# Last stage of a graph-attention kernel: order of ScalarE's and TensorE's work, the sign pass moved from VectorE to ScalarE, other load times

**Trace summary.** One profiled execution on the slowest core, in us unless ns is written; L12 is line 12 of the kernel. 1 busy time (PEld: TensorE's weight loads), 2 busy tenths in 40 slices (PEclk: granted clock), 3 DMA queues, 4 the chain that ended last, 5 costly groups with the idle time before them and its releaser, 6 DMA issues. The chain is left out here.

```text
span 1601.7 us, 34459 instructions
## 1 busy us (share of the span) xinstructions
PE 1539.7 (96%) x10250; PEld 1411.0 (88%) x10266; DVE 1373.6 (86%) x4044; ACT 1220.3 (76%) x2399; POOL 877.7 (55%) x724
## 2 busy tenths in 40 slices
PE   7999999999999999999999999999999999887887
PEld 5899999999998999999999989999999999786775
DVE  6899999999888878878787888888888887899997
ACT  4888888788877777777777787777777776687785
POOL 2465646465555545454555545666666666565553
PEclk8999999999999999999999999999999999999999
DMA  7211010110001000000000020010101001122221
GB/s 270 93 33 65 33 65 33 63 35 21 33 8 41 7 13 7 13 7 7 13 7 13 34 73 20 20 39 20 39 20 33 26 20 54 40 79 79 79 66 53
DMA packets 55058, 66.94 MB, mean 42 GB/s; under 512 B 2657, under 2 KB 47201, under 8 KB 54881
## 3 DMA queue, kind: packets, MB, share of 16 engines
q1 hardware_dynamic: 55008, 66.35, 12.8%
HBM read 53.76 MB, written 12.58 MB: 41 GB/s over the span
## 5 line engine op out<-in xcount | busy, mean ns | idle before, releaser
L965 PE MATMUL y_ps<-w_hi,gt_hi 128*128 128x256 f32 x1536 | 438.3, 285 | 6.2 <-DVE w_lo L1426 6.2
L966 PE MATMUL y_ps<-w_lo,gt_hi 128*128 128x256 f32 x1536 | 434.3, 283 | 0.0
L967 PE MATMUL y_ps<-w_hi,gt_lo 128*128 128x256 f32 x1536 | 434.2, 283 | 0.0
L763 ACT ACTIVATE z_ps<-z_ps,b_col 128x512 f32<-128x512 f32 x384 | 254.3, 662 | 147.1 <-PE z_ps L967 132.6
L1396 DVE TENSOR_TENSOR gt_lo<-z_ps,gt_hi 128x512 fp32r<-128x512 f32 x384 | 262.2, 683 | 52.2 <-ACT gt_hi L766 51.0
L965 PE MATMUL z_ps<-ht_hi,w_hi 128*128 128x512 f32 x768 | 304.9, 397 | 0.4 <-DVE ht_lo L1390 0.3
L965 PEld LDWEIGHTS y_ps<-w_hi,gt_hi 128*128 128x128 f32 x1536 | 294.2, 192 | 8.7 <-DVE w_lo L1426 6.8
L966 PE MATMUL z_ps<-ht_lo,w_hi 128*128 128x512 f32 x768 | 300.7, 392 | 0.0
L967 PE MATMUL z_ps<-ht_hi,w_lo 128*128 128x512 f32 x768 | 299.6, 390 | 0.0
L966 PEld LDWEIGHTS y_ps<-w_lo,gt_hi 128*128 128x128 f32 x1536 | 294.3, 192 | 1.9
L545 POOL TENSOR_TENSOR h_bias<-h,vec 128x1024 f32 (+1 forms) x48 | 116.3, 2422 | 327.2 <-DVE neg_max L1353 274.8
(11 more groups left out here) (155 smaller groups left out, 3433.8 us busy)
## 6 DMA issues: line engine op xcount, KB each, us to landing
h_bias<-in_adj SPq DMA_DIRECT2D x18, 512.0 KB, 4.3
state<-in_x SPq DMA_DIRECT2D x16, 512.0 KB, 3.6
mask<-mask_store SPq DMA_DIRECT2D x32, 256.0 KB, 2.8
w_raw<-in_x SPq DMA_DIRECT2D x16, 512.0 KB, 3.5
out_x<-state SPq DMA_DIRECT2D x15, 512.0 KB, 3.2
w_raw<-in_adj SPq DMA_DIRECT2D x13, 512.0 KB, 4.6
w_raw<-in_w SPq DMA_DIRECT2D x10, 512.0 KB, 4.4
mask_store<-mask SPq DMA_DIRECT2D x16, 256.0 KB, 4.4
```

The source lines that it names most:

```text
L763: nc.scalar.activation(z_ps[:, f % RING, :], z_ps[:, f % RING, :], ACT.Gelu, bias=b1_col[:, bass.ds(l * FB + f, 1)]).then_inc(g_done, 1)
L965: nc.tensor.matmul(out_ap, l_hi, r_hi, start=(first and n == 0), stop=False)
L966: nc.tensor.matmul(out_ap, l_hi, r_lo, start=False, stop=False)
L967: ins = nc.tensor.matmul(out_ap, l_lo, r_hi, start=False, stop=(last and n == len(pairs) - 1))
```

**Timings so far.**

- time, median of 3: 1607.11 us
- time of the profiled execution: 1603.49 us
- its span: 1601.7 us
- PE / DVE / ACT / POOL busy over the span: 96% / 86% / 76% / 55%

**Task.**

```python
Wh = jnp.einsum('bnf,fo->bno', h, W)
a1, a2 = (a[:F_out, 0], a[F_out:, 0])
e_src = Wh @ a1
e_dst = Wh @ a2
e = e_src[:, :, None] + e_dst[:, None, :]
e = jnp.where(e > 0, e, ALPHA * e)
e = jnp.where(adj > 0, e, NEG_INF)
attention = jax.nn.softmax(e, axis=2)
topk_vals = jax.lax.top_k(attention, K_NUM)[0]
kth = topk_vals[:, :, -1:]
attention = jnp.where(attention < kth, 0.0, attention)
h_prime = jnp.einsum('bij,bjo->bio', attention, Wh)
return jax.nn.elu(h_prime)
...
h = jnp.maximum(_layernorm(x, axis=-1), 0.0)
x = x + _L1_gnn_ref(h, adj, L1_gnn_W, L1_gnn_a)
```

**Change tried.**

- ScalarE: the edges of the next group stand between the two halves of elu's negative part; `transposed_hi` stands after `elu_exp` and `project_copy`; the first half of `final_norm` stands after the exponentials.
- The sign pass (`neg_inv = -row_inv`, 128x4) is done by ScalarE, ahead of the exponentials, and no longer by VectorE behind its reciprocal.
- TensorE: `project` of the next group stands ahead of the transposes of the probabilities.
- DMA queue: in step j the adjacency of group j+4 is issued after mask j+3, ahead of the store of group j-1; before, that of group j+3 was issued there after mask j+2.

```diff
                     wait_alone(sp, res2_done, 2 * UNITS)
-                if not (isinstance(j, int) and j + 3 >= GROUPS):
-                    wait_alone(sp, mask3_done, j + 2)
-                    load_adj(j + 3, 1 - p)
+                    load_adj(3, 1)
+                if not (isinstance(j, int) and j + 4 >= GROUPS):
+                    wait_alone(sp, mask3_done, j + 3)
+                    load_adj(j + 4, p)
...
-                for b in (1, 0):
-                    if b == 0:
-                        act.wait_ge(result_half, GRAPHS * d + 1)
-                    for c in range(b * NB, (b + 1) * NB):
-                        ins = nc.scalar.activation(below_zero[:, c, :], agg_ps[:, c, :], ACT.Relu,
-                                                   scale=neg_inv[:, c:c + 1])
-                    ins.then_inc(neg_read, 1)
+                below_half(1)
+
+            def below_half(b):
+                for c in range(b * NB, (b + 1) * NB):
+                    ins = nc.scalar.activation(below_zero[:, c, :], agg_ps[:, c, :], ACT.Relu,
+                                               scale=neg_inv[:, c:c + 1])
+                ins.then_inc(neg_read, 1)
+
+            def negative_rest(d):
+                act.wait_ge(result_half, GRAPHS * d + 1)
+                below_half(0)
+
+            def negative_scale(d):
+
+                act.wait_ge(inv_done, UNITS + d + 1)
+                if not (isinstance(d, int) and d == 0):
+                    act.wait_ge(neg_read, GRAPHS * d)
+                nc.scalar.activation(neg_inv[:, :], row_inv[:, :], ACT.Copy, scale=-1.0
+                                     ).then_inc(neg_inv_done, 1)
...
                     final_edges(k + 1, 1 - p)
+                if not first:
+                    negative_rest(k - 1)
                 if two_more:
                     h_hi(k + 2, UNITS, fht_hi[p])
-                transposed_hi(UNITS + k, pt_ps, final_pt)
+                if not more:
+                    transposed_hi(UNITS + k, pt_ps, final_pt)
                 if not first:
                     elu_exp(k - 1)
                 if more:
                     project_copy(k + 1, 1 - p)
-                if three_more:
-                    final_norm(k + 3, 0, TILES // 2)
+                    transposed_hi(UNITS + k, pt_ps, final_pt)
                 if two_more:
                     rows_hi(k + 2)
                 if more:
-                    act.wait_ge(inv_done, UNITS + k + 1)
+                    negative_scale(k)
                     exps(UNITS + k + 1, fprob[1 - p], weight, 1.0)
+                if three_more:
+                    final_norm(k + 3, 0, TILES // 2)
                 if three_more:
                     final_norm(k + 3, TILES // 2, TILES)
...
+                if more:
+                    project(k + 1, 1 - p)
                 if not (isinstance(k, int) and k == 0):
                     pe.wait_ge(neg_read, GRAPHS * k)
                     pe.wait_ge(result_half, GRAPHS * k)
                 transpose_prob(UNITS + k, (kept_done, k + 1), pt_ps, weight)
-                if more:
-                    project(k + 1, 1 - p)
-                else:
+                if not more:
                     keep_busy(1, s_ps)
...
             def final_invert(d):
                 if not (isinstance(d, int) and d == 0):
-                    dve.wait_ge(neg_read, GRAPHS * d)
+                    dve.wait_ge(neg_inv_done, d)
                     dve.wait_ge(result_half, GRAPHS * d)
                 invert(UNITS + d)
-                dve.wait_ge(inv_done, UNITS + d + 1)
-                nc.vector.tensor_scalar(neg_inv[:, :], row_inv[:, :], -1.0, None, ALU.mult
-                                        ).then_inc(neg_inv_done, 1)
```

**After the run.** Run time went down by 1.7%.

| | before | after |
|---|---|---|
| median | 1608.05 us (1606.74 to 1610.26, 4 runs) | 1581.47 us (1577.33 to 1586.05, 4 runs) |
| ratio after / before | | 0.9834, 95% interval 0.9804 to 0.9864 |
| span of the profiled execution | 1601.7 us | 1578.8 us |
| first neg_max to the end of the span | 225.97 us | 199.10 us |

The kernel is faster by 26.6 us. neg_max is VectorE's pass that negates the row maxima (128x4); there is one in each of the 16 steps. The last row leaves out what comes before the first of them.

What follows compares the result with a forecast made beforehand. VectorE was taken to bound the kernel at 13.87 us a step. Gains of 4 to 5 us in long steps, 1.5 us from loads and 2 us in first and last steps made 8 us off 1607.1: 1599 us, range 1587 to 1607.

Steps and rivals of the forecast that it cites:

- where the time stands: VectorE bounds a 13.87 us step; its 1.04 us edges' wait and 1.57 us sign pass go, together 2.6 us a step.
- the hold-up may only move: In seven like steps, neg_max in GpSimd's gap shrinks the step to about 11.3 us; behind it, nothing is gained.
- one long step in three or four gains, 4 to 5 us: Of seven like steps, up to 18 us possible; one in three or four taken to gain, 4 to 5 us.
- the rest of the stage, put at 3.5 us: Sooner loads 1.5 us; the first step or two and last three, without GpSimd mask work, another 2 us.
- what the loads are for: Sooner loads end the one 5.79 us wait for adjacency, in a step about 1.5 us longer than its neighbours: 1.5 us.
- The other side: GpSimd's second addition catches every neg_max; longer ScalarE program delays edges or transposes 0.3 us a step: 1611 us; slower 0.07.

**Why the prediction was wrong.**

The forecast was 1599 us with a range of 1587 to 1607; the change gave 1581.47 us against 1608.05 us. The direction and the hold-up were read rightly, but the size was three times too small, 8 us forecast and 26.6 us measured, and the parts that the loads and the new orders play were missed.

**Main cause.** In the steady steps of the last stage VectorE lost its 1.04 us wait for ScalarE's edges and its 1.57 us sign pass, and nothing took their place: seven steps shrank from 96.89 to 79.10 us together, the steady ones from 13.87 to 11.11 us. That the time did not come back has three conditions. The first is on neg_max, VectorE's 128x4 negation of the row maxima, which is held up while a GpSimd addition runs: it must come before the second of GpSimd's two additions starts. In the changed kernel it does, mostly some 0.1 us ahead of the first one's end; with neg_max 0.35 us later the steady steps were 13.6 us again and the stage 17.8 us longer. The second is that the adjacency must be there: with the edges and the sign pass changed, and the loads and the other orders left as they were, the steps stayed at 13.1 to 13.3 us and the stage gained only 9.7 us. The third is the new orders of projection, transposes and normalisation, for the last 0.87 us of a step: with all but them the steps were 11.98 us, and VectorE waited 0.90 us in each for the copy of the node rows. Of the 17.8 us over the seven steps, 5.6 us came with the edges and the sign pass, 6.1 us more when the sooner loads were added, and 6.1 us more with the orders.

**Right: where the time stands.** The prediction read that VectorE bounds the stage, that the edges' wait goes, and that the 128x4 sign pass takes 1.57 us only because it ends with GpSimd's addition. The sum of what could leave a step, put at 2.6 us, is 2.76 us.

**Right as a mechanism: the hold-up may only move.** With the sign pass alone moved to ScalarE the kernel took 1609.25 us, against 1609.62 us without the edit; neg_max then took 1.62 us. The Trainium skill, page "SBUF — State Buffer", section "Who interferes with whom", says that VectorE and GpSimd share a pair of ports to SBUF, held by one of them for a whole instruction, that `tensor_scalar` can be of a form that needs it, and that on this chip `tensor_reduce` never contends. For GpSimd's additions the trace agrees: neg_max as a `tensor_scalar` took up to 2.25 us under one in the changed kernel, and as a negated `tensor_reduce` 0.18 to 0.19 us in every step, which made the stage 8.0 us shorter. For GpSimd's mask pass it differs: a sign pass that came 1.55 us into one took 0.17 us and ended 1.05 us before it, so that pass did not hold VectorE for its whole length.

**The step that failed: one long step in three or four gains, 4 to 5 us.** The prediction worked out that neg_max would come near 1499.1 (its own subtraction, 1501.63 less 2.6, gives 1499.03), between additions that end at 1499.00 and start at 1499.20, and then treated the hit as a draw of luck for each step. It is no draw. The mask with its additions, and neg_max, all follow from the same event, the end of VectorE's pass that keeps the top 16. In the changed kernel the mask started 0.47 or 0.48 us and neg_max 5.50 or 5.51 us behind it, step after step: neg_max started at 1482.66, 1493.77, 1504.89, 1516.01 and 1527.12, each time 0.09 to 0.11 us ahead of the first addition's end, and took 0.17 us. (At 1538.24 the mask had started 0.2 us sooner and neg_max came 0.09 us behind that end, still in the gap.) Each kernel therefore hits or misses in nearly all of its steady steps, so that the term had two cases, near 18 us (seven steps of 2.6 us) or near nothing, and not 4 to 5 us; it measured 17.8 us. The estimate of 5.7 us from VectorE's aggregate pass to neg_max was close, 5.47 us measured, but its error of 0.2 us is as wide as the gap; with 5.47 us neg_max would have come at 1498.88 on the old rows, inside the first addition. The window for a hit is wider than the gap, too: a pass that comes inside the first addition is held only until that one ends, as in an early step of the changed kernel (from 1417.84 to 1420.04, with the addition's end at 1420.02).

**Mis-sized: the rest of the stage, put at 3.5 us.** It gave 9.1 us: 4.85 us up to the seventh neg_max and 4.23 us from the fourteenth on (the first and last steps together were put at 2 us). With 17.8 us in place of the 4 to 5 us the sum would have been 1585.8 us; the 5.6 us missing here are the rest of the way to the measured stage.

**Wrong: what the loads are for.** They were priced at 1.5 us, for the one step in the old trace whose mask had waited 5.79 us for its adjacency, read as about 1.5 us longer than its neighbours. By the starts of neg_max it was 17.01 us, 3.1 to 3.7 us longer, and it shrank to 15.00 us, but not through the loads: with the edges and the sign pass changed and the loads left as they were, its mask still waited 5.85 us and the step was 15.00 us as well. What the loads do lies in the steady steps, where the old trace shows no wait for them. There VectorE's 13.87 us hid a loop of about 13.1 to 13.3 us just under it: second addition, store, adjacency load, mask, additions. Its parts were all in the old trace: the addition ended at 1487.72, the store was issued at 1487.98, and the load behind it at 1488.97. Without the sooner loads the stage gained 9.7 us, and with them 17.2 us, so they are worth 7.5 us here.

**Not seen: the orders' part.** The stage was 208.8 us without them and 199.1 us with them. Which of the three orders does it was not tried apart.

**The other side** was every neg_max caught by GpSimd's second addition, for 1611 us. It did not come with the change. With neg_max 0.35 us later the catch did come, from the ninth neg_max on, but at 1600.93 us: the caught steps took 13.6 us in place of 13.87 us, and up to the ninth neg_max the stage took 103.9 us in place of 112.0 us.

**What to carry to other kernels.**

A tiny pass that takes far longer than its twin elsewhere, and ends within some 0.03 us of another engine's instruction each time, is likely being held up. Moving it away gained nothing here until the next pass of its form was also clear, so follow the same form down the program, or change the form. Where two engines run from the same event and wait for nothing else on the way, their distance is fixed and a near miss or a near hit repeats in every step; forecast it as two cases, not as an average. And before a bound engine is relieved, add up the loops just below it (here 13.1 to 13.3 us under 13.87 us), since a wait that is zero before the change can be what bounds the kernel after it.

**What the runs showed of the hardware.**

- A 128x4 `tensor_scalar` of VectorE took 0.17 us alone and up to 2.36 us when it came during a 2.4 us GpSimd addition of two SBUF tensors; in the cases shown it ended within 0.03 us of the addition's end. Coming 0.09 to 0.12 us ahead of the first addition's end it took 0.17 us, and with neg_max 0.35 us later it took 0.17 us in one step where it came within 0.01 us of the second one's start, and 2.35 to 2.36 us in five where it came 0.02 to 0.03 us after it.
- GpSimd's mask pass (one SBUF input, 2.77 us) did not hold it for its whole length: in the kernel before, a sign pass in the midst of one took 0.17 us, as the rows of GpSimd and VectorE below show. With the edges alone moved, nine sign passes that came 0.08 to 0.42 us into a mask pass took 0.64 to 0.98 us, and all of them ended 1.05 to 1.08 us after its start; two that came 1.84 and 1.93 us into one ended 0.02 us after its end. So the mask pass held them in its first microsecond and towards its end, and not between; why is open.

```profile
1412.26 2.77 POOL L639 TENSOR_SCALAR mask<-h_bias 128x1024 bf16<-128x1024 int32 x1
...
1413.81 0.17 DVE L1621 TENSOR_SCALAR neg_inv<-row_inv 128x4 f32<-128x4 f32 x1
```

- The reciprocal of VectorE, of the same size, was not held: 0.17 us in all steps looked at, also while an addition ran (from 1497.25, under the addition of 1496.59 to 1499.00 in the kernel before).
